# Masks of chosen experts: read back from a DRAM scratch by DMA, in place of a TensorE product per mask

## What was changed

Masks 0 to 3 are made as before. For masks 4 to 31, the one-hot rows (64 x 608, f32) are copied by VectorE from PSUM to SBUF, stored once to a DRAM scratch, and each mask is loaded from there by two DMAs, each of which spreads one row over 64 partitions. SyncE issues these loads in its fixed order among the loads of the weight pieces: masks 4 to 11 behind the store, the others one at each step of the expert loop, each when the mask twelve before has been used. There are twelve mask buffers and no longer eleven; the rows share the space of `prob1t`, so ScalarE waits for the store before it first writes there.

```diff
 def choose(j):          # order of PSUM tiles
-        if j < E0 * C1:
-            for hf in halves:
-                add("act", "sel", j, hf)
+        for hf in halves:
+            add("act", "sel", j, hf)
...
     for hf in halves:
-        add("act", "onehot_t", hf)
+        add("dve", "onehot_t", hf)
...
+            if c < 0 and e == 0:
+                choose(3)
             if c < C1 - 1 and e < E0 - 2:
-                choose(E0 * (c + 1) + e + 3)
                 value(E0 * (c + 1) + e + 2)
...
             for e in range(2):
-                choose(E0 * (c + 2) + e + 1)
                 value(E0 * (c + 2) + e)
...
-MASKS = 11
+MASKS = 12
+FROM_PE = 4
...
         prob1 = [by_group(cut(1216)) for _ in range(2)]
+        onehot_rows = region_x[0:64, cut.at:cut.at + T]
...
         prob1t = by_group(cut(1216))
...
+        onehot_hbm = nc.dram_tensor("onehot_rows", (64, T), F32, kind="Internal").ap()
...
+        def mask_loads(j):
+
+            return j // MASKS + (j % MASKS >= FROM_PE)
...
# SyncE
+            def load_mask(j):
+                c, e = j // E0, j % E0
+                if j >= MASKS:
+                    sp.wait_ge(masked, j - MASKS + 1)
+                for par in range(2):
+                    row = (2 * c + par) * E0 + e
+                    sp.dma_start(chosen[j % MASKS][64 * par:64 * par + 64, :],
+                                 onehot_hbm[row:row + 1, :].to_broadcast([64, T])).then_inc(chosen_loaded[j % MASKS], 16)
+
+            for n in range(16 + RAW):
+                load_piece(n)
...
+                if n == 15 + RAW - 1:
+                    sp.wait_ge(dve_evac, evacuated("onehot_t", 1))
+                    sp.dma_start(onehot_hbm[:, :], onehot_rows).then_inc(rows_written, 16)
+                    sp.wait_ge(rows_written, 16)
+                    for j in range(FROM_PE, MASKS):
+                        load_mask(j)
+            for c in range(-1, C1):
+                for e in range(E0):
+                    j = E0 * (c + 1) + e + 5
+                    if MASKS <= j < E0 * C1:
+                        load_mask(j)
+                    for n in SPLITS1[c].get(e, ()):
+                        if n + RAW < len(PIECES):
+                            load_piece(n + RAW)
...
# TensorE and ScalarE: choose(4) to choose(31) gone, choose(3) at c < 0, e == 0
...
# ScalarE, before its first write to prob1t
                         if c < 0:
                             project1(1)
+                            act.wait_ge(rows_written, 16)
...
# VectorE
+            def mask_ready(j):
+                if j < FROM_PE:
+                    dve.wait_ge(act_evac, evacuated("sel", j, 1))
+                else:
+                    dve.wait_ge(chosen_loaded[j % MASKS], 32 * mask_loads(j))
+
...
-                        dve.wait_ge(act_evac, evacuated("sel", j, hf))
+                        mask_ready(j)
...
-                dve.wait_ge(act_evac, evacuated("sel", i, 1))
+                mask_ready(i)
...
             value(0)
+            for hf in range(2):
+                dve.wait_ge(tiles_filled, filled("onehot_t", hf))
+                dve.wait_ge(onehot_bf_done, hf + 1)
+                V.tensor_copy(onehot_rows[:, hf * HT:(hf + 1) * HT],
+                              bank("onehot_t", hf)[0:64, 0:HT]).then_inc(dve_evac, 1)
             for i in range(4):
                 weights1(0, i)
             value(1)
```

More of the change, by code:

```diff
@@ L343, in build @@
         prob1 = [by_group(cut(1216)) for _ in range(2)]
+        onehot_rows = region_x[0:64, cut.at:cut.at + T]
+        ohwork = region_x[:, cut.at + T:cut.at + T + 384].rearrange("p (g n) -> p g n", g=6)
         prob1t = by_group(cut(1216))
@@ L348, in build @@
         gout_hi, gout_lo = gout_hl[:, 0], gout_hl[:, 1]
-        gate, onehot, ohwork = (cut(6 * 64, "p (g n) -> p g n", g=6) for _ in range(3))
+        gate, onehot = (cut(6 * 64, "p (g n) -> p g n", g=6) for _ in range(2))
         gmax, ohmax = (cut(48, "p (g n) -> p g n", g=6) for _ in range(2))
@@ L404, in build @@
         piece_loaded = [sem(f"piece_loaded{i}") for i in range(RAW)]
+        chosen_loaded = [sem(f"chosen_loaded{i}") for i in range(MASKS)]
+        rows_written = sem("rows_written")
+        onehot_bf_done = sem("onehot_bf_done")
         mlp_loaded = [sem(f"mlp_loaded{i}") for i in range(6)]
@@ L516, in _, with load_piece @@
             load("wa", wa0)
-            for n, (_, width) in enumerate(PIECES):
+            def load_piece(n):
+                width = PIECES[n][1]
                 if n >= RAW:
@@ L795, in choose @@
             def choose(j):
[L796 to L802, removed]
+                sel = constb("select")[0:64, j * C1 * 128:(j * C1 + 1) * 128]
+                for hf in range(2):
+                    p = open_tile("sel", j, hf)
+                    mm(p[:, 0:HT], sel, onehot_t[0:64, hf * HT:(hf + 1) * HT],
+                       start=True, stop=True).then_inc(tiles_filled, 1)
             def weights_transposed(c):
@@ L849, in _ @@
                 last.then_inc(tiles_filled, 1)
-            pe.wait_ge(act_evac, evacuated("onehot_t", 1))
+            pe.wait_ge(onehot_bf_done, 2)
             for j in range(3):
@@ L1222, in choose @@
             def choose(j):
[L1223 to L1229, removed]
+                for hf in range(2):
+                    act.wait_ge(tiles_filled, filled("sel", j, hf))
+                    A(chosen[j][:, hf * HT:(hf + 1) * HT], bank("sel", j, hf)[:, 0:HT],
+                      ACT.Copy).then_inc(act_evac, 1)
             def weight1(c, i):
@@ L1244, in _ @@
                 A(onehot_t[0:64, hf * HT:(hf + 1) * HT], bank("onehot_t", hf)[0:64, 0:HT],
-                  ACT.Copy).then_inc(act_evac, 1)
+                  ACT.Copy).then_inc(onehot_bf_done, 1)
             for j in range(3):
@@ L1250, in _ @@
                 for e in range(E0):
-                    if c < C1 - 1 and e < E0 - 2:
-                        choose(E0 * (c + 1) + e + 3)
+                    if c < 0 and e == 0:
+                        choose(3)
                     if 0 <= c < C1 - 1 and e < 4:
@@ L1279, in _ @@
                         project1(c + 2)
-                    for e in range(2):
-                        choose(E0 * (c + 2) + e + 1)
             norm(2)
```

## The program it belongs to

```python
gates = sigmoid((x @ w_gate).reshape(b, n, HEADS, EXPERTS).transpose(0, 2, 1, 3))
sel = argmax(gates, axis=-1)
gm = one_hot(sel, EXPERTS) * gates
values = einsum('bhne,ehdk,bnd->bhnk', gm, value_experts, x)
...                                    # causal softmax attention -> attn
out = einsum('bhij,bhjk->bhik', attn, values)
out = einsum('bhne,ehkd,bhnk->bhnd', gm, output_experts, out)
return out.sum(axis=1)
```

## Baseline

| | before |
|---|---|
| median of 3 runs | 510.04 us (506.38 to 512.46) |
| profiled execution, its own time | 511.46 us |
| its span in the profile | 509.3 us |
| TensorE busy | 431.4 us (85%) |
| VectorE busy | 287.4 us (56%) |
| ScalarE busy | 193.2 us (38%) |
| GpSimd busy | 173.3 us (34%) |
| moved by DMA | 30.30 MB, mean 59 GB/s |
| granted TensorE clock | 0.911 |

### Profiler output for the unedited kernel

The page is one execution under the profiler, slowest core; times in us unless marked ns, Lnnn a source line. Parts: engine busy times, 40 slices in busy tenths (PEclk is TensorE's granted clock), DMA queues, the critical chain, the costliest instruction groups (busy, mean ns, idle before and its releaser), DMA issues.

```text
span 509.3 us, 8736 instructions
## 1 busy us (share of the span) xinstructions
PE 431.4 (85%) x3457; PEld 378.8 (74%) x3457; DVE 287.4 (56%) x525; ACT 193.2 (38%) x417; POOL 173.3 (34%) x171
## 2 busy tenths in 40 slices
PE   6899989987894579999989998988786977659997
PEld 4679888876784467788888887878774654559997
DVE  0574566677576466537875684776844875361111
ACT  1454544353453175752453454334122333103230
POOL 0159889588977503310131313221000220110000
PEclk9979989999997697999999999999897969659996
DMA  8624100101011201011111213221000000003711
GB/s 310 241 84 168 47 2 1 42 21 42 3 62 42 82 0 42 22 42 42 42 62 42 83 42 113 96 84 41 2 0 0 4 3 1 1 0 123 255 38 50
DMA packets 10840, 30.30 MB, mean 59 GB/s; under 512 B 1832, under 2 KB 3368, under 8 KB 10672
## 3 DMA queue, kind: packets, MB, share of 16 engines
q1 hardware_dynamic: 9216, 28.24, 16.5%
q10 hardware_dynamic: 1584, 1.50, 0.9%
HBM read 29.11 MB, written 0.62 MB: 58 GB/s over the span
## 4 chain that ended last, share of the span: by engine, by line
PE 62%; DVE 18%; POOL 10%; issue 7%; ACT 2%; DMA 1%; DVEq 0%; ACTq 0%; POOLq 0%
PE ring L615 8%; PE ring L616 6%; PE ring L617 6%; POOL act_hl L1818 4%; PE acc L615 4%; PE acc L616 4%; PE acc L617 4%; PE ring L1031 3%; PE ring L1020 3%; PE ring L606 3%; POOL region_x L1847 3%; PE ring L595 2%; PE ring L765 2%; DVE region_x L1488 2%; PE ring L1050 2%
## 5 line engine op out<-in xcount | busy, mean ns | idle before, releaser
L1804 POOL TENSOR_TENSOR w_lo<-raw,w_hi 128x1024 fp32r<-128x1024 f32 (+1 forms) x30 | 70.1, 2340 | 144.1 <-ACT w_hi L1121 144.0
L615 PE MATMUL ring<-hn_hi,w_hi 128*128 128x304 f32 x256 | 85.2, 333 | 16.3 <-DVE region_x L1481 7.4
L616 PE MATMUL ring<-hn_lo,w_hi 128*128 128x304 f32 x256 | 79.2, 309 | 0.0
L617 PE MATMUL ring<-hn_hi,w_lo 128*128 128x304 f32 x256 | 79.0, 308 | 0.0
L615 PEld LDWEIGHTS ring<-hn_hi,w_hi 128*128 128x128 f32 x256 | 49.9, 195 | 27.4 <-DVE region_x L1481 8.6
L615 PE MATMUL acc<-act_hl,w_hi 128*128 128x304 f32 x160 | 52.6, 329 | 13.3 <-DVE act_hl L1505 10.7
L1607 DVE TENSOR_TENSOR act_hl<-region_x 128x1216 fp32r<-128x1216 f32 x32 | 53.2, 1674 | 0.8 <-PE acc L617 0.5
L616 PE MATMUL acc<-act_hl,w_hi 128*128 128x304 f32 x160 | 51.2, 320 | 0.0
L617 PE MATMUL acc<-act_hl,w_lo 128*128 128x304 f32 x160 | 51.0, 319 | 0.0
L617 PEld LDWEIGHTS ring<-hn_hi,w_lo 128*128 128x128 f32 x256 | 50.0, 195 | 0.0
L616 PEld LDWEIGHTS ring<-hn_lo,w_hi 128*128 128x128 f32 x256 | 49.8, 195 | 0.1
(11 more groups left out here) (216 smaller groups left out, 830.3 us busy)
## 6 DMA issues: line engine op xcount, KB each, us to landing
raw<-in_pieces SPq DMA_DIRECT2D x26, 512.0 KB, 3.3
region_x<-in_mlp SPq DMA_DIRECT2D x9, 512.0 KB, 4.7
raw<-in_mlp SPq DMA_DIRECT2D x7, 512.0 KB, 3.4
region_x<-in_patches SPq DMA_DIRECT2D x6, 288.0 KB, 5.3
csb<-in_csb SPq DMA_DIRECT2D x1, 1596.0 KB, 14.1
raw<-in_pieces SPq DMA_DIRECT2D x4, 256.0 KB, 2.6
region_x<-in_wlin ACTq DMA_DIRECT2D x6, 128.0 KB, 5.7
out_t<-region_x SPq DMA_DIRECT2D x4, 152.0 KB, 1.9
```

Source lines behind the costliest of these rows:

```text
L615: mm(out, w[0][cols_w], x[0][cols_x], start=start, stop=False)
L616: mm(out, w[0][cols_w], x[1][cols_x], start=False, stop=False)
L617: return mm(out, w[1][cols_w], x[0][cols_x], start=False, stop=stop)
L1804: G.tensor_tensor(w_lo[:, n % SPLIT, 0:width], raw[:, n % RAW, 0:width], w_hi[:, n % SPLIT, 0:width].bitcast(F32), ALU.subtract).then_inc( ...
```

## On the chip

The edit saved 3.3% of the run time.

The changed kernel takes 492.24 us (median of 4 runs, 489.87 to 494.6) beside 508.43 us for the kernel before (4 runs, 506.38 to 512.46): a ratio of 0.9672 with a 95% interval of 0.9590 to 0.9754. So the change saves 13 to 17 us, where 12 were forecast; by the first ratio the time is 0.9672 x 508.43 = 491.8 us, just under the low end of the range.

A forecast was written before the change was run, and what follows sets the result against it. The prediction took TensorE as the limit in the mixture attention. From 510.0 us it took off 15.7 for mask products and added back 3 for VectorE and 1 at the start: 498.3, told as 498 us, range 492 to 504.

The forecast's parts named there:

- The DMA hides: Mask store and loads stay off the path: first mask back near 210 us, value 4 ending its first half near 211.5.
- The feared way to the other side: Mask pairs taking 5 us, not about 1.5, would delay masks 4 to 11 and weights: near 516 us; slower by over 1%: 0.04.
- 28 pairs at 0.56 us = 15.7 us: Mixture attention: each mask costs TensorE 0.56 us, shape change included; removing 28 of 32 saves 15.7 us.
- a faster TensorE meets VectorE: In one stretch VectorE is busy 16.13 of 18 us, so 3 us of the gain is taken as lost.
- the ring of banks: The ring of four banks would serve values alone after the change; no time was given for this.
- May hold TensorE for about 1 us: At the start VectorE copies the rows' two halves before its sums and second value, costing TensorE about 1 us.

The follow-up runs named there:

- a second comparison: The changed kernel, unaltered, run again on the same chip as base for the follow-up runs: 493.16 us beside 506.43 us for the kernel before, ratio 0.9741.

## Looking back

### Why the forecast was right in direction and too small

Forecast were 498 us, 12 less than 510. Measured was a ratio of 0.9672 (491.8 us beside 508.43), and in a second comparison 0.9741: 13 to 17 us. "The loop" below is the time from the first transposes of attention weights to the norm behind the output experts.

**The main cause.** The kernel is faster because TensorE no longer makes 28 of 32 masks in its own order, and because the 56 mask tiles with their copies by ScalarE no longer take turns with the values in the ring of four banks. With products, tiles and copies put back and the masks still loaded by DMA, the kernel took 1.0018 times the time of the kernel before (0.9979 to 1.0056): everything was lost again. With the products alone put back, 5.6 of the 13.1 us that were gained in one comparison returned (a ratio of 0.9852, with a wide interval, 0.9764 to 0.9940), and with 56 ScalarE copies alone 1 us, which is not separable. The parts don't add up, because each opens or closes a wait of another.

**The DMA hides: right.** The forecast had the first mask back near 210 us and later ones ahead of need. The loads land in 3.4 us (median) and a pair is issued every 1.28 us, under the 1.67 us of a value. Without store and loads the loop took 136.34 us and with them 136.35. The feared way to the other side, 5 us for a pair, did not come.

**28 pairs at 0.56 us = 15.7 us: too large for the products themselves.** The price was read where a pair stands alone, and there it holds (0.55). Twelve of the 28 stand in steps of the expert loop that also make attention scores, where a pair cost 0.13 us on average, in the kernel before and with the products alone put back. So the products are worth about 16 x 0.55 + 12 x 0.13 = 10.4 us.

**"VectorE is busy for 16.13 of 18 us; there a faster TensorE meets VectorE, and I take 3 us of the gain as lost": the step that failed, and with it the ring of banks, which was said to serve values alone from then on and was given no time.** No loss is seen: in the changed kernel TensorE no longer waits in the loop for VectorE to read a score. Part of that busy time was not work. In the kernel before, VectorE's timeline in that stretch has these rows, and GpSimd's has its splits, which make the low parts of the weights, beside them (start us, us, work):

```profile
253.83 3.63 DVE L1607 TENSOR_TENSOR act_hl<-region_x 128x1216 fp32r<-128x1216 f32 x1
...
261.43 1.52 DVE L1566 TENSOR_TENSOR region_x<-region_x 76x2 f32<-76x2 f32 x1
```

```profile
253.79 2.38 POOL L1804 TENSOR_TENSOR w_lo<-raw,w_hi 128x1024 fp32r<-128x1024 f32 x1 [8.92 <-ACT w_hi L1121]
260.56 2.37 POOL L1804 TENSOR_TENSOR w_lo<-raw,w_hi 128x1024 fp32r<-128x1024 f32 x1 [4.38 <-ACT w_hi L1121]
```

The same instructions take 1.42 and 0.16 us elsewhere (the median of the first is 1.424 us). Each of the long ones began while a split ran: the second ended with it (262.95 beside 262.93), the first 1.29 us after it (257.46 beside 256.17). So (3.63 - 1.42) + (1.52 - 0.16) = 3.6 of the 16.13 us was VectorE being held, and its work was 12.6 of 18 us. The Trainium skill says as much in "SBUF — State Buffer", section "Who interferes with whom": a VectorE instruction with two inputs in SBUF and a GpSimd instruction that reads SBUF exclude each other for the length of an instruction, and the second one waits. The traces agree with it. In the changed kernel the long multiply by the mask is gone (1.407 to 1.428 us for all 32); the eight small ones are held longer, 7.2 us in all for 4.0.

And on the ring the meeting went the other way. Before, TensorE waited in six places for VectorE to read a score, since mask tiles took the banks in between; after, it waits there no more, and with products, tiles and copies put back the same six waits return. The profile lists 2.9 us for them, but they cost more. Around the wait at 242.41 us, listed with 0.35 us, the starts of matmuls come 0.66 and 0.25 us apart, for 0.14 elsewhere, and the step that holds it takes 5.33 us in the kernel before and 4.70 with the products alone put back. Over the loop, less the half clock, the kernel before takes 150.3 us and the kernel with the products alone 140.8, and this one makes one pair more (0.55 us); 3.8 us of the distance are a shorter wait ahead of the transposes. That leaves 9.5 + 0.55 - 3.8 = 6.2 us for the waits for banks. The term of 3 us had the wrong sign, and the one that was left out was worth twice as much.

**"May hold TensorE for about 1 us" at the start: too small.** The place was right. Masks 4 to 8 should have saved some 2.8 us before the first transposes. From the first mask product to these transposes the kernel before took 19.94 us, and the two traces of the changed kernel 19.67 and 21.24, so the start costs 2.5 us in the one and 4.1 in the other. In the slower one the rows show why: VectorE's copies of the rows push its sums by 1.6 us, the last small multiply then begins 0.18 us behind GpSimd's first split of this stage and takes 2.19 us for 0.16, and TensorE pauses for 2.5 us; from 208.7 to 212.2 us its clock is at half. In the other trace that multiply began 0.02 us ahead of the split and took 0.16 us, and no pause came; but the clock was at half until 210.7 us, where the kernel before had full clock from 203.8 on, and by the 1.5 us that a stretch of 3.4 us at half clock cost in the loop, these 6.9 us are worth 3 by estimate. Whether the change has a part in that clock stays open. A kernel with that split moved later did not test the pause, since its one trace had the half clock as well.

**The sum.** 10.4 us of products and 6.2 us of waits for banks, less 2.5 to 4.1 us at the start, make 12.5 to 14.1; 13 to 17 were measured. In the loop alone 13.9 us are gained after 3 us of clock are set aside, and they are accounted for: 7.6 are products (23 pairs: 11 x 0.55 + 12 x 0.13), 6.2 are waits for banks, and 0.2 a shorter wait ahead of the transposes. The 6.2 come from a subtraction between two traces; the steps with scores show 3.2 of them directly. The clock moved both kernels by 1.5 us here and there from run to run; that it explains the distance between the two comparisons (0.9672 and 0.9741, 3.5 us) is argued and not shown. That the forecast of 12 us came so near is in part luck: products priced 5 us too high and a start priced 1.5 to 3 us too low stood against a loss of 3 us that did not come and 6 us that were left out.

### What to carry to other kernels

Price an operation that is to be removed at every kind of place where it stands, and count the banks and the in-order turns that it holds as well as its own time. Before a busy share is read as work, compare the durations of one instruction form: a 76 x 2 multiply that takes 1.5 us here and 0.16 elsewhere is a wait, and the busy share counts it. A constant or a mask that is known early can come back from DRAM at no cost to the path, as here, if its loads are issued some steps ahead and faster than they are used; the copy that feeds the store was not free, since it moved the work behind it on VectorE. Read a wait from the lengths of whole steps as well as from the idle time that a profile lists.

### What the hardware showed that was not expected

- VectorE and GpSimd held each other in both directions: a 76 x 2 multiply took up to 2.26 us where its least is 0.157, and a split of 128 x 512 that takes 1.30 us took 2.30 where it began during a VectorE multiply by a mask (241.32 us, beside a multiply that ran from 241.07 for 1.41 us). Which came first decided: the same small multiply took 2.19 to 2.26 us in the four traces in which it began 0.11 to 0.18 us behind a split, and 0.16 in the two in which it began 0.02 us ahead.
- Mask products over 64 rows ran among score products over 64 rows and cost 0 or 0.26 us a pair there, not the 0.55 that they cost between values.
- With nearly the same work ahead of it, TensorE's granted clock at the start of the stage was 0.50 in the first trace of the changed kernel and 1.00 in the second (stretches: us, then PE, PEld, DVE, ACT, POOL busy, clock, DMA share, GB/s):

```profile
204.00:206.00 2.00, 2.00 (x8) 1.04 (x7) 1.86 (x7) 1.78 (x6) 0.00 (x0) 0.50 0.26 57
```

```profile
204.00:206.00 2.00, 1.76 (x13) 1.27 (x11) 1.79 (x9) 1.57 (x4) 0.68 (x1) 1.00 0.21 45
```
